# Weights of 128 columns for the inner product of a fused attention and feed-forward kernel

## The chip, the cores and the metric

The kernel runs on the 8 cores of one Trainium2 chip. Every core works on one of the 8 sequences and there is no traffic between them. The time of an execution is that of its slowest core, in microseconds (us) on the device. The kernel before takes 330.52 us (median of 3 runs, 329.42 to 330.74).

## The reference, cut to what matters

Per core, x is one sequence of T = 2048 tokens with D = 1024 features:

```python
logits = (x @ Wq + bq) @ (x @ Wk + bk).T        # causal: keys after the query masked
probs  = softmax(logits, over the QUERY axis) / 32
x = layernorm(x + x + probs @ (x @ Wv + bv))
s = x @ Win + bin_                              # M = 64 inner values of a token
h = relu(s[..., None] * W1 + b1)                # 16 hidden values for each of the 64
g = einsum('btmh,mh->btm', h, W2) + b2          # "the inner product", back to 64
x = layernorm(x + g @ Wout + bout)
```

## The kernel before, in words

**First half (to about 123 us).** V = x Wv (line 236), B = Wk Wq^T (line 283), small products with the biases (lines 315 to 339; the last of them signal the semaphore pU), the first quarter of K' = B x (line 353), and 128 narrow matmuls at line 366. Its weights wv, wkT and wqT lie at the right side of SBUF and are dead after pU. Then the same addresses hold xs (eight f32 tiles of x), HT and other buffers of the second half.

**Second half.** A loop over steps s = 0 to 11 and another over s = 12 to 16 with the order of every engine written out by hand. A step works on one key tile: scores (line 529, with a mask product at 534), the next part of K' (545, until s = 11), the product of V with the probabilities for tile s-1 in two halves of 512 columns (573), the 64 inner values of tile s-1 (557 and 561), and pieces of the feed-forward part of an earlier tile (s-3 in steps 3 to 11, s-2 from step 12, both tiles 8 and 9 in step 11):

- `ffn_t` (586, 587): the inner values, scaled by DVE into sb2 (line 734), are brought to the layout [two copies of 64 values, 128 tokens], twice: one copy in PSUM for DVE, one for ACT.
- relu: ACT makes 5 (line 912) and DVE 3 (line 751) of the 8 tiles of HT, [128 hidden values, 128 tokens].
- `ffn_g` (593): 8 matmuls sum over HT. The weights are slices of w2d, a table [128, 8 x 64] whose slice k holds W2 values on two stacked 64 x 64 diagonals; the result g_ps is 64 x 128. The group stands between the two halves of the V product, or behind them from step 11 on. It signals pG. `ffn_g_last` (616) does it for tile 15.
- `gev` (742): DVE adds b2 and writes gTs, bf16. In DVE's order it stands at the end of a step, behind the softmax scaling (705, 709, 716), until tile 8; tile 9 has its gev ahead of the residual sum of tile 10 (722).
- `ffn_o` (603): 2 matmuls of gTs with Wout, after gev has signalled; then `ffn_t` of the next tile follows on TensorE and `zpre` (757) on DVE.

The bias products at line 625 (3 matmuls with slices of w2d, one column each) stand at the head of the second half. Ahead of them TensorE waits for `sFfn` to reach 80, that is for five small loads: mask, ident, w2d, and two for wout.

**Loads.** POOL's queue issues casting f32-to-bf16 loads (xT, wkT, wqT, wvT, then the five above at lines 227 to 231); SP's queue issues plain ones. After pU, SP issues the first eight x tiles, 4 MB (line 949). Semaphores carry all order.

Of the kernel before, what the change touches and what calls it, by code (L numbers as in the profile page):

```python
# [7 lines left out]
BF16 = mybir.dt.bfloat16  # L8
# [6 lines left out]
M, INNER = 64, 16  # L15
# [11 lines left out]
BANK6, BANK7 = 6 * 512, 7 * 512  # L27
# [6 lines left out]
def big_slots():  # L34

    slot, n = {}, 0
    for s in range(LATE):
        for c in range(NCH[s]):
            slot["s", s, c] = n % 3
            n += 1  # L40
        slot["k", 4 + s] = n % 3
        n += 1
        if s >= 1:
            slot["r", s - 1] = n % 3
            n += 1
        if s >= 3:
            slot["o", s - 3] = n % 3
            n += 1
    slot["o", 9] = 2
    for s in range(LATE, NT + 1):  # L50
        if s < NT:
            slot["s", s, 0] = 2
        slot["r", s - 1] = s % 2
        slot["o", s - 2] = 2
    slot["o", 15] = 1
    return slot


SLOT = big_slots()
BASE = [0, 1024, 2048]  # L60


def build_nc(debug=False):
    nc = bass.Bass("TRN2", target_bir_lowering=False)

    def din(name, shape):
        return nc.dram_tensor(name, shape, F32, kind="ExternalInput").ap()
# [10 lines left out]
    bin_h = din("bin2", [128, 1])  # L78
    w1c_h = din("w1c", [128, 8])
    b1c_h = din("b1c", [128, 8])  # L80
    w2d_h = din("w2d", [128, 8 * M])
    b2c_h = din("b2c", [M, 1])
    wout_h = din("wout", [M, D])
    boutr_h = din("boutr", [1, D])
# [6 lines left out]
    def sbl(name, shape, dtype):  # L91
        return left.enter_context(nc.sbuf_tensor(name + "_sb", shape, dtype, side="left"))

    def sem(name):
        return sems.enter_context(nc.semaphore(name))

    ps = left.enter_context(nc.psum_tensor("ps", [128, 4096], F32))
# [9 lines left out]
    winc = sbl("winc", [128, NDC * M], BF16)  # L107
    winc2 = sbl("winc2", [128, NDC * M], BF16)
    WU = sbl("WU", [128, NDC * 65], BF16)
    w2d = sbl("w2d", [128, 8 * M], BF16)  # L110
    wout = sbl("wout", [M + 1, D], BF16)
    w1c = sbl("w1c", [128, 8], F32)
    b1c = sbl("b1c", [128, 8], F32)
# [5 lines left out]
    b1h = sbl("b1h", [128, 8], BF16)  # L119
# [47 lines left out]
    sCst, sFfn, sFb, sWin, sZst = sem("sCst"), sem("sFfn"), sem("sFb"), sem("sWin"), sem("sZst")  # L167
    sXs = [sem(f"sXs{k}") for k in range(NXS)]

    pV, pCs, pB, pW, pU, pK, pVw = (sem("pV"), sem("pCs"), sem("pB"), sem("pW"), sem("pU"),  # L170
                                    sem("pK"), sem("pVw"))
# [33 lines left out]
    with nc.Block() as block:  # L205
# [5 lines left out]
        @block.gpsimd  # L211
        def _(g):
            g.wait_ge(sX1[2], 16)
            for b, sXb in ((2, sX2), (3, sX3)):
                for k in range(4):
                    g.dma_start(out=xT3[:, 2 * k:2 * k + 2, b * 512:b * 512 + 512],
                                in_=xt4[b, :, 2 * k:2 * k + 2, :]).then_inc(sXb[k], 16)
            g.dma_start(out=bqkv[:, :], in_=bqkv_h).then_inc(sCst, 16)
            for kc in range(NDC):
                g.dma_start(out=wkT[:, kc * D:(kc + 1) * D],  # L220
                            in_=wkT_h[kc * 128:(kc + 1) * 128, :]).then_inc(sWk[kc], 16)
                g.dma_start(out=wqT[:, kc * D:(kc + 1) * D],
                            in_=wqT_h[kc * 128:(kc + 1) * 128, :]).then_inc(sWq[kc], 16)
            g.wait_ge(aX1, 8)
            g.dma_start(out=wvT.rearrange("p (c o) -> p c o", c=NDC),
                        in_=wvT_h.rearrange("(c p) o -> p c o", p=128)).then_inc(sWvT, 16)
            g.dma_start(out=mask[:, :], in_=mask_h).then_inc(sFfn, 16)
            g.dma_start(out=ident[:, :], in_=ident_h).then_inc(sFfn, 16)
            g.dma_start(out=w2d[:, :], in_=w2d_h).then_inc(sFfn, 16)
            g.dma_start(out=wout[0:M, :], in_=wout_h).then_inc(sFfn, 16)  # L230
            g.dma_start(out=wout[M:M + 1, :], in_=boutr_h).then_inc(sFfn, 16)

# [257 lines left out]
        def sbr(name, shape, dtype):  # L490
            return right.enter_context(nc.sbuf_tensor(name + "_sb", shape, dtype, side="right"))

        xs = sbr("xs", [128, NXS * D], F32)
        HT = sbr("HT", [128, 2 * D], BF16)
        junk = sbr("junk", [128, D], BF16)
        bst = sbr("bst", [128, 2, 12], F32)
        mv = sbr("mv", [128, 2, 2], F32)

# [7 lines left out]
        def sb_tok(it):  # L506
            return sb2[:, (it % 2) * 128:(it % 2 + 1) * 128]

        g_ps = ps[0:M, BANK7 + 128:BANK7 + 256]
        g15_ps = ps[0:M, BASE[SLOT["r", 15]]:BASE[SLOT["r", 15]] + 128]  # L510

        @block.tensor
        def _(t):
# [75 lines left out]
            def ffn_g(it):  # L589
                t.wait_ge(aH, NRA * (it + 1))  # L590
                t.wait_ge(vH, (8 - NRA) * (it + 1))
                for k in range(8):
                    ins = t.matmul(g_ps, w2d[:, k * M:(k + 1) * M],  # L593
                                   HT[:, (it % 2) * D + k * 128:(it % 2) * D + (k + 1) * 128],
                                   start=(k == 0), stop=(k == 7))
                ins.then_inc(pG, 1)
# [13 lines left out]
            def ffn_g_last(it):  # L610
                for n, k in enumerate((0, 5, 1, 6, 2, 7, 3, 4)):
                    if k < NRA:
                        t.wait_ge(aH, NRA * it + k + 1)
                    else:
                        t.wait_ge(vH, (8 - NRA) * it + k - NRA + 1)
                    ins = t.matmul(g15_ps, w2d[:, k * M:(k + 1) * M],
                                   HT[:, (it % 2) * D + k * 128:(it % 2) * D + (k + 1) * 128],
                                   start=(n == 0), stop=(n == 7))
                ins.then_inc(pG, 1)
# [2 lines left out]
            t.wait_ge(vSet, 2)  # L622
            t.wait_ge(vB1, 3)
            for k in range(NRA, 8):
                ins = t.matmul(ps[0:M, BANK7:BANK7 + 1], w2d[:, k * M:(k + 1) * M], b1h[:, k:k + 1],
                               start=(k == NRA), stop=(k == 7))
            ins.then_inc(pB2, 1)
            for s in range(LATE):
# [25 lines left out]
            for s in range(LATE, NT + 1):  # L654
# [7 lines left out]
                ffn_o(s - 2)  # L662
            ffn_t(15)
            ffn_g_last(15)
            ffn_o(15)

        @block.vector
        def _(v):
# [69 lines left out]
            def gev(it):  # L738
                v.wait_ge(pG, it + 1)
                if it >= 2:  # L740
                    v.wait_ge(pO, it - 1)
                v.tensor_scalar(gTs[0:M, (it % 2) * 128:(it % 2) * 128 + 128],
                                g15_ps if it == 15 else g_ps,
                                b2x[:, 0:1], None, ALU.add).then_inc(vG, 1)

            def vrelu(it):
# [61 lines left out]
            for s in range(LATE):  # L808
                if s >= 3:
                    vrelu(s - 3)  # L810
                if s >= 2:
                    resid(s - 2)
                if s >= 4:
                    zpre(s - 4)
                smax(s, 0)
                if s >= 2:
                    sev(s - 2)
                if NCH[s] == 2:
                    smax(s, 1)
                if s == LATE - 1:  # L820
                    gev(s - 3)
                if s >= 4:
                    norm2(s - 4)
                scale(s)
                if s == LATE - 1:
                    vrelu(s - 2)
                    zpre(s - 3)
                    gev(s - 2)
                elif s >= 3:
                    gev(s - 3)  # L830
# [142 lines left out]
def _host_layout(inputs):  # L973
    f32 = np.float32

    def get(name):
        return np.asarray(inputs[name], dtype=f32)

    def by_half(a):
        return a.reshape(M, 8, 2).transpose(2, 0, 1).reshape(128, 8)  # L980

    w2d = np.zeros((2, M, 8, M), dtype=f32)
    rows = np.arange(M)
    w2 = by_half(get("L0_ffn_W2")).reshape(2, M, 8)
    for hh in range(2):
        w2d[hh, rows, :, rows] = w2[hh]
    at = np.arange(128)
    d = {
        "wqT": get("L0_attn_Wq").T,
        "wkT": get("L0_attn_Wk").T,  # L990
        "wv": get("L0_attn_Wv").reshape(NDC, 128, 2, 512).transpose(2, 0, 1, 3),
        "wvT": get("L0_attn_Wv").T,
        "bqkv": np.concatenate([get("L0_attn_" + n).reshape(8, 128).T
                                for n in ("bq", "bk", "bv")], axis=1),
        "bvr": get("L0_attn_bv").reshape(1, D),
        "win": get("L0_ffn_Win").reshape(NDC, 128, M).transpose(1, 0, 2).reshape(128, NDC * M),
        "bin2": np.tile(get("L0_ffn_bin_").reshape(M, 1), (2, 1)),
        "w1c": by_half(get("L0_ffn_W1")),
        "b1c": by_half(get("L0_ffn_b1")),
        "w2d": w2d.reshape(128, 8 * M),  # L1000
        "b2c": get("L0_ffn_b2").reshape(M, 1),
        "wout": get("L0_ffn_Wout"),
        "boutr": get("L0_ffn_bout").reshape(1, D),
        "mask": np.where(at[None, :] >= at[:, None], f32(0.0), f32(-1e30)),
        "ident": np.eye(128, dtype=f32),
    }
    return {k: np.ascontiguousarray(a) for k, a in d.items()}
# [15 lines left out]
```

## Time and profile before

The profiled execution took 330.26 us, 0.26 us under the median. Its slowest core is core 2, with a span of 328.7 us from first to last instruction; 1.6 us lie around it.

| | |
|---|---|
| spans of the 8 cores | 326.2 to 328.7 us |
| TensorE matmul busy | 301.7 us (92%), 2020 instructions |
| TensorE weight load busy | 150.2 us (46%), 2053 |
| DVE busy | 157.2 us (48%) |
| ACT busy | 150.8 us (46%) |
| line 593 (`ffn_g`) | 120 loads, 120 matmuls, 15 groups |

Busy time is the sum of the durations of an engine's instructions. Matmuls are pipelined: the next starts before the last has ended, so the distance from start to start, not the duration of one, is what TensorE spends on it. PE is TensorE's matmul side, PEld its weight loads, which run beside matmuls where they can.

### The profile page before, as it was taken

The numbers are of one execution on the slowest core, as the hardware profiler recorded it, in microseconds if no ns is written. First come the engines' busy times: TensorE is split into PE (matmuls) and PEld (weight loads), VectorE is DVE, ScalarE is ACT, GpSimd is POOL, SyncE is SP. The second block draws the span as 40 slices with busy tenths as digits, with TensorE's granted clock in tenths as the row PEclk, the third lists the DMA queues.
The fourth block names the chain that finished last, engine by engine and source line by source line (L and its number), as shares of the span: only waits on it lengthen the run. The fifth ranks groups of instructions, "written<-read, shape, count | busy, mean of one in ns | idle before, by whom it ended". The sixth has DMA issues, their size and how long they took to land.

```text
span 328.7 us, 5851 instructions; the slowest of 8 cores (326.2 to 328.7 us)
## 1 busy us (share of the span) xinstructions
PE 301.7 (92%) x2020; PEld 150.2 (46%) x2053; DVE 157.2 (48%) x373; ACT 150.8 (46%) x327; POOL 18.7 (6%) x35
## 2 busy tenths in 40 slices
PE   3679999999999999999999999999999988999950
PEld 0224444444456474445444455445455444555420
DVE  1243334440011013346575775674664667666774
ACT  3366000000521333456657757756746766666650
POOL 0006960000000000000000000000000000000000
PEclk9979999999999999999999999999999999999975
DMA  7999999999500960000001131231132131111104
GB/s 166 324 341 246 159 164 164 162 155 168 76 2 27 271 216 2 0 2 1 0 2 67 63 129 66 64 128 68 64 131 102 47 108 65 67 63 67 48 30 180
DMA packets 16254, 34.54 MB, mean 105 GB/s; under 512 B 2465, under 2 KB 4641, under 8 KB 16226
## 3 DMA queue, kind: packets, MB, share of 16 engines
q1 hardware_dynamic: 10016, 25.44, 23.7%
q0 software_dynamic: 6208, 8.73, 18.0%
q8 instruction: 17, 0.28, 0.3%
q14 instruction: 11, 0.09, 0.1%
q10 hardware_dynamic: 2, 0.00, 0.0%
HBM read 34.50 MB, written 8.39 MB: 130 GB/s over the span
## 4 chain that ended last, share of the span: by engine, by line
PE 81%; DVE 7%; issue 4%; DMA 3%; SPq 3%; ACT 1%; DVEq 1%; ACTq 0%
PE ps L236 16%; PE ps L529 16%; PE ps L573 15%; PE ps L545 12%; PE ps L283 8%; PE ps L353 4%; DMA P_sb<-xt 3%; PE ps L603 2%; PE ps L593 2%; DVE xs_sb L722 1%; SPq L471 1%; PE ps L366 1%; SPq L473 1%; DVE HT_sb L751 1%; PE ps L557 1%
## 5 line engine op out<-in xcount | busy, mean ns | idle before, releaser
L236 PE MATMUL ps<-wv_sb,xT_sb 128*128 128x512 bf16 x251 | 60.2, 399 | 6.8 <-DVE xT_sb L385 4.9
L573 PE MATMUL ps<-V_sb,P_sb 128*128 128x512 bf16 x262 | 62.0, 380 | 0.9 <-issue 0.5
L529 PE MATMUL ps<-xT_sb,Kp_sb 128*128 128x512 bf16 (+3 forms) x312 | 60.6, 347 | 0.5 <-issue 0.2
L236 PEld LDWEIGHTS ps<-wv_sb,xT_sb 128*128 128x128 bf16 x256 | 25.4, 101 | 42.0 <-issue 15.2
L545 PE MATMUL ps<-xT_sb,B_sb 128*128 128x512 bf16 x188 | 43.2, 379 | 0.6 <-DVE xs_sb L722 0.3
L912 ACT ACTIVATE HT_sb<-ps,b1x_sb,w1c_sb 128x128 bf16<-128x128 f32 x80 | 29.6, 459 | 28.3 <-PE ps L587 28.3
L529 PEld LDWEIGHTS ps<-xT_sb,Kp_sb 128*128 128x128 bf16 x320 | 29.2, 98 | 27.1
L573 PEld LDWEIGHTS ps<-V_sb,P_sb 128*128 128x128 bf16 x272 | 25.6, 98 | 29.4
L462 ACT ACTIVATE B_sb<-ps 128x1024 bf16<-128x1024 f32 x8 | 7.9, 1026 | 62.7 <-PE ps L283 62.7
L391 DVE TENSOR_TENSOR V_sb<-ps,bvb_sb 128x512 bf16<-128x512 f32 x32 | 20.2, 684 | 33.0 <-PE ps L236 32.9
L865 ACT ACTIVATE P_sb<-ps,eb_sb 128x1024 bf16<-128x1024 f32 (+7 forms) x24 | 20.7, 862 | 19.1 <-DVE eb_sb L688 19.0
L545 PEld LDWEIGHTS ps<-xT_sb,B_sb 128*128 128x128 bf16 x192 | 18.5, 98 | 21.7 <-issue 0.6
L283 PE MATMUL ps<-wqT_sb,wkT_sb 128*128 128x512 bf16 x124 | 28.0, 379 | 0.2
L675 DVE TENSOR_REDUCE nm_sb<-ps 128x1 f32<-128x1024 f32 (+7 forms) x24 | 21.8, 910 | 12.1 <-PE ps L529 12.1
L440 ACT ACTIVATE Kp_sb<-ps,w_s_sb 128x512 bf16<-128x512 f32 x32 | 20.1, 680 | 14.5 <-PE ps L353 12.5
L751 DVE TENSOR_SCALAR HT_sb<-ps,w1c_sb,nb_sb 128x128 bf16<-128x128 f32 x48 | 16.8, 404 | 19.9 <-PE ps L587 19.9
L876 ACT ACTIVATE junk_sb<-xs_sb,nmean_sb 128x1024 bf16<-128x1024 f32 x15 | 17.2, 1148 | 13.2 <-DVE nmean_sb L726 13.2
L801 DVE TENSOR_SCALAR xs_sb<-xs_sb,nmean_sb,rstd_sb 128x1024 f32<-128x1024 f32 x15 | 12.1, 809 | 16.5 <-ACT rstd_sb L895 16.5
L757 DVE SCALAR_TENSOR_TENSOR xs_sb<-xs_sb,rstd_sb,ps 128x1024 f32<-128x1024 f32 x15 | 19.2, 1279 | 0.6 <-PE ps L603 0.6
L283 PEld LDWEIGHTS ps<-wqT_sb,wkT_sb 128*128 128x128 bf16 x128 | 12.2, 97 | 15.2 <-issue 1.2
L722 DVE SCALAR_TENSOR_TENSOR xs_sb<-xs_sb,ps 128x1024 f32<-128x1024 f32 x15 | 18.1, 1208 | 0.0
L889 ACT ACTIVATE junk_sb<-xs_sb,nmean_sb 128x1024 bf16<-128x1024 f32 x15 | 17.1, 1142 | 1.7 <-DVE nmean_sb L761 1.7
(108 smaller groups left out, 244.1 us busy)
## 6 DMA issues: line engine op xcount, KB each, us to landing
xs_sb<-x SPq DMA_DIRECT2D x16, 512.0 KB, 4.8
z<-xs_sb SPq DMA_DIRECT2D x15, 512.0 KB, 2.8
Kp_sb<-wv SPq DMA_DIRECT2D x16, 256.0 KB, 8.5
P_sb<-xt SPq DMA_DIRECT2D x16, 256.0 KB, 9.3
xT_sb<-xt POOLq DMA_DIRECT2D x8, 256.0 KB, 11.0
wkT_sb<-wkT POOLq DMA_DIRECT2D x8, 256.0 KB, 23.9
wqT_sb<-wqT POOLq DMA_DIRECT2D x8, 256.0 KB, 24.6
P_sb<-wvT POOLq DMA_DIRECT2D x1, 2048.0 KB, 44.5
```

Of the source, the lines that this page charges most:

```text
L236: return t.matmul(ps[:, k * 1024 + vt * 512:k * 1024 + vt * 512 + 512], xT[:, kc * T + tt * 128:kc * T + tt * 128 + 128], wv[:, kc * D + v ...
L283: return t.matmul(ps[:, o:o + 512], wkT[:, kc * D + dc * 128:kc * D + dc * 128 + 128], wqT[:, kc * D + h * 512:kc * D + h * 512 + 512], st ...
L391: v.tensor_tensor(V3[:, tt, vt * 512:vt * 512 + 512], pair(n % 4)[:, vt * 512:vt * 512 + 512], bvb[:, vt * 512:vt * 512 + 512], ALU.add).t ...
L440: a.activation(Kp[:, oc * T + nt * 512:oc * T + nt * 512 + 512], ps[:, k * 1024 + h * 512:k * 1024 + h * 512 + 512], AF.Identity, bias=w_s ...
L529: ins = t.matmul(ps[:, BASE[k] + s0:BASE[k] + s0 + sw], Kp[:, kc * T + jc * 128:kc * T + jc * 128 + 128], xT[:, kc * T + i0 + s0:kc * T + ...
L545: ins = t.matmul(ps[:, k * 1024 + h * 512:k * 1024 + h * 512 + 512], B[:, kc * D + oc * 128:kc * D + oc * 128 + 128], xT[:, kc * T + nt * ...
L573: ins = t.matmul(ps[:, k * 1024 + vt * 512:k * 1024 + vt * 512 + 512], P[:, o:o + 128], V[:, jc * VS + vt * 512:jc * VS + vt * 512 + 512], ...
L675: v.tensor_reduce(dst[:, jc:jc + 1], ps[:, b:b + w], AX.X, ALU.max, negate=True).then_inc(vMax, 1)
L722: v.scalar_tensor_tensor(xsl(it), xsl(it), 2.0, pair(SLOT["r", it]), ALU.mult, ALU.add, accum_out=ysum[:, it:it + 1]).then_inc(vY, 1)
L751: v.tensor_scalar(HT[:, (it % 2) * D + k * 128:(it % 2) * D + (k + 1) * 128], s2_ps, w1c[:, k:k + 1], nb1[:, k:k + 1], ALU.mult, ALU.max). ...
L865: a.activation(P[:, off:off + w], ps[:, b:b + w], AF.Exp, bias=eb[:, 2 * jc + c:2 * jc + c + 1], scale=1.0, accum_out=S_s[:, 2 * jc + c:2 ...
L912: a.activation(HT[:, (it % 2) * D + k * 128:(it % 2) * D + (k + 1) * 128], st_ps, AF.Relu, bias=b1x[:, k:k + 1], scale=w1c[:, k:k + 1]).th ...
```

## The change

The table has slices of 128 columns in place of 64: W2's diagonals stand in columns 0 to 63 and again in 64 to 127. The matmuls of lines 593, 616 and 625 take 128 columns and write 128 partitions of PSUM; the readers still take the first 64. The table moves from the left side of SBUF to the right one, where the first half's weights were, and so its load leaves its place in POOL's queue and stands behind a wait for pU.

```diff
-    w2d_h = din("w2d", [128, 8 * M])
+    w2d_h = din("w2d", [128, 8 * 128])
...
-    w2d = sbl("w2d", [128, 8 * M], BF16)
...
             g.dma_start(out=ident[:, :], in_=ident_h).then_inc(sFfn, 16)
-            g.dma_start(out=w2d[:, :], in_=w2d_h).then_inc(sFfn, 16)
             g.dma_start(out=wout[0:M, :], in_=wout_h).then_inc(sFfn, 16)
...
+        w2d = sbr("w2d", [128, 8 * 128], BF16)
...
-        g_ps = ps[0:M, BANK7 + 128:BANK7 + 256]
-        g15_ps = ps[0:M, BASE[SLOT["r", 15]]:BASE[SLOT["r", 15]] + 128]
+        g_ps = ps[:, BANK7 + 128:BANK7 + 256]
+        g15_ps = ps[:, BASE[SLOT["r", 15]]:BASE[SLOT["r", 15]] + 128]
+
+        @block.gpsimd
+        def _(g):
+            g.wait_ge(pU, 1)
+            g.dma_start(out=w2d[:, :], in_=w2d_h).then_inc(sFfn, 16)
...
-                    ins = t.matmul(g_ps, w2d[:, k * M:(k + 1) * M],
+                    ins = t.matmul(g_ps, w2d[:, k * 128:(k + 1) * 128],
...
-                                g15_ps if it == 15 else g_ps,
+                                (g15_ps if it == 15 else g_ps)[0:M, :],
...
-    w2d = np.zeros((2, M, 8, M), dtype=f32)
+    w2d = np.zeros((2, M, 8, 2 * M), dtype=f32)
...
         w2d[hh, rows, :, rows] = w2[hh]
+        w2d[hh, rows, :, M + rows] = w2[hh]
```

Lines 616 and 625 change their slices as line 593 does.

## Rows read from the trace of the kernel before

**Rows 1.** The page, part 4: the chain that ended last, by engine.

```profile
PE 81%; DVE 7%; issue 4%; DMA 3%; SPq 3%; ACT 1%; DVEq 1%; ACTq 0%
```

**Rows 2.** Groups by line and form, whole span: count, busy us and mean ns, idle.

```profile
L593 PEld LDWEIGHTS ps<-HT_sb,w2d_sb 128*64 128x64 bf16 x120 | 7.1, 109 | 6.4 <-issue 6.4
L561 PEld LDWEIGHTS ps<-V_sb,P_sb 128*128 128x128 bf16 x136 | 5.1, 98 | 0.0
...
L573 PE MATMUL ps<-V_sb,P_sb 128*128 128x512 bf16 x262 | 62.0, 380 | 0.9 <-issue 0.5
```

**Rows 3.** Timeline of PE, steps 14 and 15: start us, length us of the merged piece.

```profile
290.41 3.19 PE L573 MATMUL ps<-V_sb,P_sb 128*128 128x512 bf16 x14
293.53 0.63 PE L593 MATMUL ps<-HT_sb,w2d_sb 128*64 128x128 bf16 x8
294.10 0.41 PE L557 MATMUL ps<-winc_sb,xT_sb 128*128 128x64 bf16 x8
...
295.59 3.18 PE L573 MATMUL ps<-V_sb,P_sb 128*128 128x512 bf16 x14
298.61 0.61 PE L529 MATMUL ps<-xT_sb,Kp_sb 128*128 128x128 bf16 x8
299.06 0.22 PE L534 MATMUL ps<-mask_sb,ident_sb 128*128 128x128 bf16 x1
```

**Rows 4.** Timeline of PE, the head of the second half.

```profile
118.70 4.29 PE L366 MATMUL ps<-WU_sb,xT_sb 128*128 128x65 bf16 x128
122.92 0.26 PE L625 MATMUL ps<-b1h_sb,w2d_sb 128*64 128x1 bf16 x3
123.33 1.68 PE L529 MATMUL ps<-xT_sb,Kp_sb 128*128 128x512 bf16 x7 [0.16 <-issue]
```

**Rows 5.** Timeline of DVE: gev of tiles 0, 2, 4, 5, 12.

```profile
165.66 0.34 DVE L742 TENSOR_SCALAR gTs_sb<-ps,b2x_sb 64x128 bf16<-64x128 f32 x1 [0.48 <-PE ps L593]
...
190.62 0.34 DVE L742 TENSOR_SCALAR gTs_sb<-ps,b2x_sb 64x128 bf16<-64x128 f32 x1
...
214.86 0.34 DVE L742 TENSOR_SCALAR gTs_sb<-ps,b2x_sb 64x128 bf16<-64x128 f32 x1
226.58 0.34 DVE L742 TENSOR_SCALAR gTs_sb<-ps,b2x_sb 64x128 bf16<-64x128 f32 x1
...
294.34 0.34 DVE L742 TENSOR_SCALAR gTs_sb<-ps,b2x_sb 64x128 bf16<-64x128 f32 x1 [0.57 <-PE ps L593]
```

**Rows 6.** Timeline of PE: ffn_o of the same five tiles.

```profile
166.47 0.60 PE L603 MATMUL ps<-wout_sb,gTs_sb 65*128 65x512 bf16 x2
...
191.22 0.59 PE L603 MATMUL ps<-wout_sb,gTs_sb 65*128 65x512 bf16 x2 [0.26 <-DVE gTs_sb L742]
...
215.63 0.60 PE L603 MATMUL ps<-wout_sb,gTs_sb 65*128 65x512 bf16 x2
...
227.73 0.60 PE L603 MATMUL ps<-wout_sb,gTs_sb 65*128 65x512 bf16 x2
...
294.94 0.59 PE L603 MATMUL ps<-wout_sb,gTs_sb 65*128 65x512 bf16 x2
```

**Rows 7.** Timelines of DVE and PE: first DVE work of a step, and tile 15's ffn_t.

```profile
179.66 1.05 DVE L751 TENSOR_SCALAR HT_sb<-ps,w1c_sb,nb_sb 128x128 bf16<-128x128 f32 x3 [1.14 <-PE ps L587]
...
308.27 0.22 PE L586 MATMUL ps<-ident_sb,sb_sb 128*128 128x128 bf16 x1 [0.26 <-DVE sb_sb L734]
```

**Rows 8.** DMA issues in windows: KB each, median us from issue to landing.

```profile
xs_sb<-x SPq DMA_DIRECT2D x8, 512.0 KB, 9.3
...
xT_sb<-xt POOLq DMA_DIRECT2D x1, 256.0 KB, 7.4
```

**Rows 9.** Windows: length, busy of PE, PEld, DVE, ACT, POOL, then clock, DMA share, GB/s.

```profile
108.00:112.00 4.00, 4.00 (x20) 1.77 (x19) 0.00 (x0) 1.27 (x2) 0.00 (x0) 1.00 0.97 223
...
120.00:123.00 3.00, 3.00 (x95) 2.94 (x92) 1.17 (x4) 0.23 (x1) 0.00 (x0) 1.00 0.33 127
...
312.00:317.00 5.00, 2.87 (x40) 1.83 (x40) 3.46 (x9) 2.01 (x8) 0.00 (x0) 1.00 0.14 54
317.00:328.00 11.00, 1.99 (x7) 0.65 (x6) 6.94 (x13) 2.85 (x8) 0.00 (x0) 0.50 0.38 143
```

More of the change, by code:

```diff
@@ L615, in ffn_g_last @@
                         t.wait_ge(vH, (8 - NRA) * it + k - NRA + 1)
-                    ins = t.matmul(g15_ps, w2d[:, k * M:(k + 1) * M],
+                    ins = t.matmul(g15_ps, w2d[:, k * 128:(k + 1) * 128],
                                    HT[:, (it % 2) * D + k * 128:(it % 2) * D + (k + 1) * 128],
@@ L624, in _ @@
             for k in range(NRA, 8):
-                ins = t.matmul(ps[0:M, BANK7:BANK7 + 1], w2d[:, k * M:(k + 1) * M], b1h[:, k:k + 1],
+                ins = t.matmul(ps[:, BANK7:BANK7 + 1], w2d[:, k * 128:(k + 1) * 128], b1h[:, k:k + 1],
                                start=(k == NRA), stop=(k == 7))
@@ L999, in _host_layout @@
         "b1c": by_half(get("L0_ffn_b1")),
-        "w2d": w2d.reshape(128, 8 * M),
+        "w2d": w2d.reshape(128, 8 * 128),
         "b2c": get("L0_ffn_b2").reshape(M, 1),
```

## The prediction, made before the changed kernel was run

> **What bounds the kernel now.** I read the chain of waits first: TensorE's matmuls hold 81% of it and DVE 7% [rows 1]. So most of the span is TensorE's own work, and what shortens that counts, except where a step ends with DVE. The grouped lines come next. The change touches three lines; line 593 has 120 of their 131 matmuls. A weight load of 64 columns is recorded at 109 ns and one of 128 columns at 98 ns: the narrow one is longer. And 6.4 us of idle time stands on the load side ahead of line 593 [rows 2], 0.43 us for each of the 15 groups, where line 561, with wide weights, has none. To see what this costs the matmul side I put two pieces of the PE timeline side by side, both 8 matmuls with a moving operand of 128 columns behind a run of the V product; one has narrow weights, the other wide ones [rows 3]:
>
> - Entry. The narrow group starts at 293.53, 0.07 us before the recorded end of the matmul ahead of it (290.41 + 3.19 = 293.60). The wide one starts at 298.61, 0.16 us before that end (298.77). Since the last matmul is of the same kind in both, the narrow group comes 0.09 us later.
> - Inside. 0.63 against 0.61 us from first start to last end: 0.02 us more.
> - Exit. From the first start to the next line: 0.57 us (294.10 - 293.53) against 0.45 us (299.06 - 298.61). So 0.12 us more, 0.02 of it inside, 0.10 behind the last matmul.
>
> The cost of narrow weights is thus not in the steady step but at both borders of a group: 0.11 us ahead of its signal pG and 0.10 us behind it, 0.21 us in all. The waits that stand at the group's head don't explain the entry: line 625 shows the same without relu results to wait for. It starts 0.07 us before the end of the piece ahead of it (122.92 against 122.99), whose matmuls follow one another every 0.03 us and so should be left about 0.16 us before their end [rows 4].
>
> One rule bears on this. The Trainium skill (page "TensorE: Matmul & The Clock Gate", section "Weight-path perf modes") says that a fast weight load is on when the number of weights is 128 and the type isn't FP32. By that rule the new slices get it; the trace agrees so far as 98 ns is less than 109, though it does not show the factor of about 2 that the page gives as measured.
>
> **The change, part by part.**
>
> *Line 593, 15 groups, 0.21 us each on TensorE: 3.15 us of matmul side.* What of it reaches the end depends on what releases `ffn_o` in each step. gTs starts at 190.62 and `ffn_o`, which was waiting, at 191.22, so `ffn_o` can start 0.60 us after gTs has [rows 5, 6]. I add 0.60 to each gTs and compare:
>
> - Tile 0: ready at 166.26, started at 166.47. TensorE is 0.21 us behind the release, and gTs itself waited for the group (0.48 us idle ahead of it), so it moves 0.11 us too. The whole 0.21 us counts.
> - Tiles 1 to 3, shown by tile 2: ready at 191.22, started at 191.22. gTs did not wait for the group; it stands behind DVE's own queue. That queue began with relu, released by `ffn_t` of the step before (1.14 us of idle ahead of it, [rows 7]), so DVE and ACT close a loop from `ffn_t` to `ffn_o` that has no part in line 593. The faster group only makes TensorE wait longer: 0.
> - Tile 4: ready at 215.46, started at 215.63. 0.17 us counts, then DVE is late.
> - Tile 5: ready at 227.18, started at 227.73, 0.55 us of room. Tiles 6 to 8 have more. 4 x 0.21 = 0.84 us.
> - Tiles 9, 11, 12 and 13, shown by tile 12: ready at 294.94, started then, but gTs waited 0.57 us for the group. The part ahead of pG counts, 0.11 us, and the exit is lost in the wait: 4 x 0.11 = 0.44 us. For tile 9 what is released is the residual sum behind gev, which is the same shift.
> - Tile 10: as tile 2, 0.
> - Tile 14: from 308.27 the end is set by tile 15's normalisation, which waits for DVE [rows 7]; its group lies beside that: 0.
>
> Sum 0.21 + 0.17 + 0.84 + 0.44 = 1.66 us. Ends: 0 if the border cost is no matter of the width; 3.15 us if every wait at gTs moved along.
>
> *Line 616, tile 15.* Its 8 matmuls wait for the relus one by one, and its gev stands behind DVE's `zpre` of tile 14: 0. If that cover were gone, its borders would give the 0.21 us of one group.
>
> *Line 625.* It leaves 0.09 us at the entry. The next piece is shown from 123.33 with 7 matmuls and 0.16 us of "issue" ahead: the record of the first of eight is missing, and with 0.22 us for one (3.18 less the 0.38 us of a single one, over 13, [rows 2, 3]) it began at 123.11. From 122.92 that is 0.19 us for three matmuls which the row ahead shows possible at 0.03 each [rows 4]: 0.10 us more. Gain 0.19 us, all on the chain, if the table is there. Ends 0 and 0.19.
>
> *The load.* It leaves POOL's queue ahead of wout's two, which then land a little earlier than needed; nothing waits there. It comes back as one issue on POOL behind pU, at about 105.1, twice as large (128 x 1024 elements, 256 KB as bf16). What stands behind POOL's wait is this load alone. TensorE needs it at 122.92 [rows 4], 17.8 us later. The nearest row is the first casting load of the kernel, also 256 KB, issued on POOL while SP's transfers filled the engines: 7.4 us from issue to landing [rows 8]. So I expect it at 112.5, 10 us early. It competes with SP's eight x tiles, 9.3 us at the median [rows 8] and a DMA share of 0.97 from 108 to 112 [rows 9]. They get slower by its half megabyte, some 2 us at the 223 GB/s of that row. The first is used by the residual sum of tile 0, far behind. Value 0. Upper end: served behind all eight tiles. Their transfers end in the window 120 to 123, whose share has fallen to 0.33 [rows 9]; the load would land between about 124 and 127, if it first began then, and TensorE stands 1 to 4 us.
>
> *The wider output.* 128 partitions in place of 64, 131 matmuls, no more columns and no other reader: 0. The rows of 128 x 128 products at line 529 bound it, 0.45 us for eight. Buffers on the left side move by 1 KB: 0, and no row speaks of that.
>
> *The tail.* From 317 on the clock is at 0.50 (1.2 GHz), after 5 us in which TensorE was busy for 2.87 [rows 9]. The last `ffn_o` and what follows come 1.9 us earlier. If the fall keeps its distance, nothing changes. If it stays at 317, one or two matmuls of 0.38 us run at 2.4 GHz in place of the 0.6 that they took: up to 0.3 us of gain, and as much loss if it comes a stretch earlier. Value 0, ends -0.3 and +0.3.
>
> **Sum.** 1.66 + 0.19 = 1.85 us. The profiled execution took 330.26 us, so 328.41; it stood 0.26 us under the median, so the median becomes 328.7 us.
>
> **The rivals.**
>
> *The borders are not of the width* (a switch of operands or PSUM bank costs them). For it: 98 against 109 ns is a small step. Against it: the wide groups of rows 3 switch too, and line 625 has the entry cost with other operands. Result 330.5, no change.
>
> *All of it counts.* DVE's and ACT's loop might shrink with less waiting elsewhere, and the tail's clock might help: 3.15 + 0.19 + 0.3 = 3.6 us, 326.9. Against it: tiles 1 to 3 and 10 have DVE behind its own queue, in rows that have no word of line 593. A half of it, 327.7, is more likely than the whole.
>
> *The table comes late.* The mechanism: the casting load is served behind the x tiles and TensorE stands at the wait for sFfn with all of the second half behind it. At 124 it costs 1.1 us and leaves 0.8 of the gain, 329.8. It decides from 124.8, where the gain is used up; at 127 it costs 4.1 us less 1.85, so 332.8, and a fall of the clock on top if the stand is long enough. Against it: 7.4 us beside full engines. For it: the landing of a casting load against plain ones issued at the same moment is not in this trace.
>
> *The wide load is the dearer one.* In this kernel: 120 loads of twice the width, at worst 0.11 us more each if none hides, 13 us, so 343. Against it are the rows: a wide load takes 98 ns and eight of them pass in 0.45 us. By the Trainium skill (same page, section "LDWEIGHTS") the load time is the number of columns over 1.2, which would be 53 ns more for each load, 6.4 us over 120; the trace disagrees, as 64 columns take longer than 128 here.
>
> **How the numbers follow.** The forecast has 0.62; its own range is 328.0 to 329.5, from one loop more or less counting (0.2 to 0.4 us), the tail and a median's scatter (the three runs before spread 1.3 us). No change has 0.13, more than 1.85 us 0.13, the late table 0.10 (a third of it beyond the gain), the dear load 0.02. The range for 8 in 10 is 327.3 to 330.8. Half a per cent, about what a measurement of this kernel can tell from no change, is 1.65 us, so the border is at 328.87, only 0.2 us over the forecast. Faster: 0.6 of the forecast's 0.62 and all of the 0.13, 0.50. Slower (over 332.2): 0.05. The rest, 0.45, is within.
>
> **What would show it.** Each group of line 593 followed after 0.45 and not 0.57 us, and begun 0.16 us before the end of the piece ahead; the idle time of 6.4 us on the load side gone. The waits at line 603 for tiles 1 to 3, 10 and 14 longer by 0.2 us. Line 625 begun without a wait, the table landed near 112. The forecast is wrong if the step of the group stays, if gTs of tiles 1 to 3 comes earlier against `ffn_t` of the step before, or if TensorE stands near 123.

## The result and the profile after

The changed kernel takes 329.46 us (median of 13 runs, 328.48 to 330.87) against 330.74 us for the kernel before, measured beside it. The ratio is 0.9955, with a 95% interval of 0.9938 to 0.9973: 1.5 us less, 0.9 to 2.1. The forecast was 1.85 us. A second sample gave 0.9959 (0.9944 to 0.9973). Now and then an execution takes over 1.5% longer, with a lower granted clock on the cores of one die or of both (of the 13 of the kernel before one took 386.91 us), and such executions stand in no ratio and no mean here. The lines of the kernel file moved: 366 is now 364, and every later line of the second half has 4 more (593 is 597, 603 is 607, 616 is 620, 625 is 629, 573 is 577, 529 is 533, 557 is 561, 561 is 565, DVE's 742 is 746).

Three views of the changed kernel: the instructions of line 597 (for those of before see [rows 2]), who waited for whom, and the chain by engine (before in [rows 1]):

```profile
L597 PEld LDWEIGHTS ps<-HT_sb,w2d_sb x120: 95/98/98, 166.6 to 312.5; 128*128 128x128 bf16 x120
L597 PE MATMUL ps<-HT_sb,w2d_sb x120: 216/219/219, 166.8 to 312.6; 128*128 128x128 bf16 x120
...
PEld ps L597 <- issue: 0.4, 1, 0.4
...
PE 77%; DVE 9%; issue 4%; DMA 3%; SPq 2%; ACT 2%; DVEq 1%; ACTq 0%
```

The first two rows give min, median and max in ns, the third the idle time in us, how many times and the longest. The loads take 98 ns in place of 109. The idle time on the load side, 6.4 us in 15 groups, is down to 0.4 us at one. TensorE's share of the chain fell by 4 points and DVE's rose by 2. The timeline of PE around one group, with the wide group of another line behind it, as in [rows 3]:

```profile
290.97 3.19 PE L577 MATMUL ps<-V_sb,P_sb 128*128 128x512 bf16 x14
294.00 0.61 PE L597 MATMUL ps<-HT_sb,w2d_sb 128*128 128x128 bf16 x8
294.44 0.40 PE L561 MATMUL ps<-winc_sb,xT_sb 128*128 128x64 bf16 x8
...
296.04 3.18 PE L577 MATMUL ps<-V_sb,P_sb 128*128 128x512 bf16 x14
299.05 0.61 PE L533 MATMUL ps<-xT_sb,Kp_sb 128*128 128x128 bf16 x8
299.50 0.22 PE L538 MATMUL ps<-mask_sb,ident_sb 128*128 128x128 bf16 x1
```

The group begins 0.16 us before the recorded end of the piece ahead (294.16), lasts 0.61 us and is followed after 0.44 us. It can't be told from line 533's any more. The head and the end of the second half, for both kernels on core 2 (the kernel before first, its head is in [rows 4]):

```profile
318.90 1.01 PE L603 MATMUL ps<-wout_sb,gTs_sb 65*128 65x512 bf16 x2 [0.86 <-DVE gTs_sb L742]
```

```profile
121.82 3.35 PE L364 MATMUL ps<-WU_sb,xT_sb 128*128 128x65 bf16 x99
125.01 0.21 PE L629 MATMUL ps<-b1h_sb,w2d_sb 128*128 128x1 bf16 x3
...
319.23 1.01 PE L607 MATMUL ps<-wout_sb,gTs_sb 65*128 65x512 bf16 x2 [0.89 <-DVE gTs_sb L746]
```

From the first bias product to the last `ffn_o` it was 318.90 - 122.92 = 195.98 us and is 319.23 - 125.01 = 194.22 us. I call this the stretch below. It is a better measure than the whole time: over the eight cores of the kernel before it spans 195.99 to 196.03 us and with the change 194.19 to 194.28 on seven of them (the eighth is the open point below), while what lies ahead of it differs by 3 to 4 us from core to core in both kernels (the last matmul of line 366 or 364 starts between 120.7 and 125.0). Most of that comes from the clock in the first 30 us: in the changed kernel the cores 0 and 6, which kept 1.00 there, begin line 629 at 122.2 and 121.4, and core 2, whose granted clock was 0.50 (1.2 GHz) from 19.3 to 26.1, after 6.8 us in which TensorE was busy for 3.4, begins it at 125.0. The group at 629 also starts 0.16 and not 0.07 us before the end of the piece ahead (125.01 against 125.17), another 0.09 us. In sum 1.76 + 0.09 = 1.85 us.

Cut at the starts of `ffn_t`, core 2, in us:

| part of the stretch | before | after | difference | forecast |
|---|---|---|---|---|
| head to ffn_t of tile 0 | 32.01 | 31.89 | -0.12 | -0.10 |
| with ffn_o of tile 0 | 11.97 | 11.80 | -0.17 | -0.21 |
| tiles 1, 2, 3 | 12.31, 12.44, 12.12 | 12.31, 12.44, 12.13 | +0.01 | 0 |
| tile 4 | 12.30 | 12.12 | -0.18 | -0.17 |
| tiles 5 to 8 | 12.10, 12.13, 12.18, 9.72 | 11.88, 11.91, 11.96, 9.49 | -0.89 | -0.84 |
| tile 9 | 9.82 | 9.75 | -0.07 | -0.11 |
| tile 10 | 9.48 | 9.48 | 0 | 0 |
| tiles 11, 12, 13 | 8.81, 8.81, 9.16 | 8.69, 8.69, 9.05 | -0.35 | -0.33 |
| tile 14 and the last ffn_o | 7.06, 3.57 | 7.05, 3.57 | -0.01 | 0 |

### The profile page after: what moved, and what is told of

It is laid out like the page before. It is cut to its first block, busy times and chain, and to the rows that moved or that the text cites. A ratio compares the mean times of both kernels' runs of the same rounds, so it can differ in the third digit from the quotient of the medians.

```text
span 328.3 us, 5852 instructions; the slowest of 8 cores (324.8 to 328.3 us)
## 1 busy us (share of the span) xinstructions
PE 299.6 (91%) x2020; PEld 151.0 (46%) x2053; DVE 157.2 (48%) x373; ACT 150.5 (46%) x327; POOL 18.7 (6%) x35
## 4 chain that ended last, share of the span: by engine, by line
PE 77%; DVE 9%; issue 4%; DMA 3%; SPq 2%; ACT 2%; DVEq 1%; ACTq 0%
PE ps L234 16%; PE ps L577 15%; PE ps L533 14%; PE ps L549 11%; PE ps L281 8%; PE ps L351 4%; DMA P_sb<-xt 3%; PE ps L607 2%; DVE xs_sb L726 2%; PE ps L597 2%; DVE HT_sb L755 1%; SPq L469 1%; PE ps L364 1%; DVE xs_sb L761 1%; SPq L471 1%
## 5 line engine op out<-in xcount | busy, mean ns | idle before, releaser
L234 PE MATMUL ps<-wv_sb,xT_sb 128*128 128x512 bf16 x251 | 61.0, 403 | 7.7 <-DVE xT_sb L383 5.9
L679 DVE TENSOR_REDUCE nm_sb<-ps 128x1 f32<-128x1024 f32 (+7 forms) x24 | 21.8, 910 | 11.8 <-PE ps L533 11.8
```

The source lines that it names most:

```text
L234: return t.matmul(ps[:, k * 1024 + vt * 512:k * 1024 + vt * 512 + 512], xT[:, kc * T + tt * 128:kc * T + tt * 128 + 128], wv[:, kc * D + v ...
L679: v.tensor_reduce(dst[:, jc:jc + 1], ps[:, b:b + w], AX.X, ALU.max, negate=True).then_inc(vMax, 1)
```

## The experiments

Each ratio is to the kernel before, with its 95% interval; stretches are of core 2, or a range over the eight cores.

**1. The place and the late load alone.** The changed kernel with slices of 64 columns:

```diff
-        w2d = sbr("w2d", [128, 8 * 128], BF16)
+        w2d = sbr("w2d", [128, 8 * M], BF16)
```

> The place and the late load alone: slices of 64 columns, at the right side of SBUF, loaded behind pU. Theory (the gain is the borders of narrow weights): no gain, ratio to the kernel before 1.000 within 0.003; line 593's groups keep 0.57 us to the next line and the stretch from line 625 to the last ffn_o stays at 196.0 us; the table (half as large as in the changed kernel) lands 5 to 10 us after its issue, before TensorE asks. Rival (the gain comes from the place or from the loads' order): ratio 0.995 and a stretch near 194.2 us.

Ratio 0.9993 (0.9976 to 1.0009), stretch 195.98 to 196.02 us. The borders are back, and the idle time of the loads too:

```profile
L597 PEld LDWEIGHTS ps<-HT_sb,w2d_sb x120: 106/110/110, 167.2 to 314.5; 128*64 128x64 bf16 x120
```

So place and order of the loads give nothing, and the 1.76 us of the stretch is the width's. The table, half as large here, landed 5.4 to 11.0 us after its issue.

**2. The width without the late load.** The table takes the place of bvb, which is dead after the last V tile.

```diff
-        w2d = sbr("w2d", [128, 8 * 128], BF16)
+        w2d = bvb
...
-            g.wait_ge(pU, 1)
+            g.wait_ge(vV, 32)
```

> The width without the late load: slices of 128 columns in the place of bvb, which is dead after the last V tile, so that the table is asked for at about 71 us and not beside the x tiles at 105. Theory: the late load costs nothing, so this is the changed kernel again: ratio 0.995, stretch from line 625 to the last ffn_o 194.2 us, and x tiles landing 1 to 3 us earlier with no one waiting for them. Rival (the late load costs what the forecast was short of, or disturbs the head of the second half, as the 1.0 us that one core lost there): ratio 0.993 or less, and no core with a longer first step.

Ratio 0.996 (0.9946 to 0.9974), stretch 194.15 to 194.32 us. The table landed at 89 to 92 us. The time is that of the changed kernel: the late load costs nothing that this can tell.

**3. Slices of 96 columns.** Lines 620 and 629 and the output change in the same way.

```diff
-                    ins = t.matmul(g_ps, w2d[:, k * 128:(k + 1) * 128],
+                    ins = t.matmul(g_ps, w2d[:, k * 128:k * 128 + 96],
```

> Slices of 96 columns (the first 96 of each 128), output 96 partitions. Theory (a load of fewer than 128 columns is of another kind, which can't be taken ahead across the border): the border costs are back in full, 0.57 us or a little more from the first start of a group to the next line, stretch 196.0 to 196.5 us, ratio 1.000. Rival (the cost shrinks in step with the missing columns): half of it, 0.51 us and 195.1 us, ratio 0.9975.

Both theories missed. Ratio 0.9937 (0.9922 to 0.9952), stretch 194.30 to 194.39 us. The groups and loads of line 597 (timeline of PE, then the grouped line):

```profile
292.48 0.61 PE L597 MATMUL ps<-HT_sb,w2d_sb 128*96 128x128 bf16 x8
292.92 0.40 PE L561 MATMUL ps<-winc_sb,xT_sb 128*128 128x64 bf16 x8
...
L597 PEld LDWEIGHTS ps<-HT_sb,w2d_sb 128*96 128x96 bf16 x120 | 8.6, 123 | 3.3 <-issue 0.4
```

A load of 96 columns takes 123 ns, longer than one of 64 (109) or 128 (98), and still the group is followed after 0.44 us. So the length of a load is not what the borders cost: it hides beside matmuls of 128 columns. It shows mainly at line 629, whose matmuls have one column; they follow one another after 0.045 us in place of 0.025, and that makes the head 0.05 us longer.

**4. Narrow and wide in turn.**

```diff
                 for k in range(8):
-                    ins = t.matmul(g_ps, w2d[:, k * 128:(k + 1) * 128],
+                    n = M if k in (1, 3, 5) else 128
+                    ins = t.matmul(g_ps[0:n, :], w2d[:, k * 128:k * 128 + n],
```

> In each group of ffn_g the slices 1, 3 and 5 are narrow (64 columns), the others wide: three narrow runs in a group in place of one. Theory (each change of width costs, about 0.09 us in and 0.10 out): a group lasts 0.45 + 3 x 0.19 = 1.0 us to the next line; of 0.57 us more than in the changed kernel all counts at tiles 0, 4 to 9 and 11 to 13 (10 x 0.57), and what the wait at ffn_o leaves at tiles 1, 2 and 3 (0.2, 0.1 and 0.45), in sum 6.4 us more: stretch near 200.6 us, ratio 1.015. Rival (the cost is one of the group's head and tail): a group of 0.45 to 0.57 us, ratio 0.995 to 1.000.

Ratio 1.015 (1.0121 to 1.0179), stretch 201.3 to 201.4 us on six cores; two had 203.8 and 203.9. Of their 2.4 to 2.5 us some 0.6 to 0.7 is a stand at the head, that is a time in which TensorE does nothing, and I come back to it. The other 1.7 us is the clock: on these two it was granted at 0.50 for 3.4 us (from 272.2 and 271.7), just behind a wait of 1.25 us for DVE that all eight cores have, and the part of tile 9 took 12.11 in place of 10.42 us.

```profile
295.86 1.28 PE L598 MATMUL ps<-HT_sb,w2d_sb 128*128 128x128 bf16 x8
296.98 0.40 PE L561 MATMUL ps<-winc_sb,xT_sb 128*128 128x64 bf16 x8
```

(From 597 on the lines of this kernel are one further.) A group lasts 1.12 us to the next line, 0.67 us more for three narrow runs, 0.22 for each. The cost belongs to every change between 64 columns and more, in both directions, wherever it stands. The stretch grew by 7.2 us where 6.4 were expected, as each change costs a little more here than 0.19.

**5. Slices of 65 columns.** As experiment 3, with 65 for 96.

> Slices of 65 columns, one more than before the change. The slices of 96 had no border cost though their loads are longer (123 ns recorded), so the first theory (full 128 needed) is gone. New theory: 64 columns are a half of the array and such a load is handled as another shape, whose change waits for what runs; 65 is past it. Groups of 0.45 us to the next line, entry 0.22 us behind the last V matmul, stretch from line 625 to the last ffn_o 194.3 us, ratio 0.995. Rival (the border cost is one of narrowness and sets in somewhere between 64 and 96): 0.57 us, 196.0 us, ratio 1.000.

Ratio 0.9937 (0.9917 to 0.9958), stretch 194.21 to 194.26 us. The timeline of PE and the grouped loads:

```profile
291.54 0.61 PE L597 MATMUL ps<-HT_sb,w2d_sb 128*65 128x128 bf16 x8
291.99 0.40 PE L561 MATMUL ps<-winc_sb,xT_sb 128*128 128x64 bf16 x8
...
L597 PEld LDWEIGHTS ps<-HT_sb,w2d_sb x120: 108/112/112, 165.3 to 311.3; 128*65 128x65 bf16 x120
```

One column more than before, a load that is no shorter (112 ns against 109), and the whole gain is there. The cost sets in between 65 and 64, at half of the array.

**6. Half of the rows.** The changed kernel with 64 rows in place of 65 at `ffn_o`; the bias row of Wout is left out.

```diff
-                                   gTs[:, (it % 2) * 128:(it % 2 + 1) * 128],
-                                   wout[:, vt * 512:(vt + 1) * 512], start=True, stop=True)
+                                   gTs[0:M, (it % 2) * 128:(it % 2 + 1) * 128],
+                                   wout[0:M, vt * 512:(vt + 1) * 512], start=True, stop=True)
```

> The changed kernel with 64 rows in place of 65 in the products of line 607 (ffn_o): the bias row of Wout is left out. If the border cost belongs to a half of the array in either direction, rows too, each of the 16 ffn_o groups now pays about 0.09 us in and 0.10 out, nearly all on the chain (ffn_o releases ffn_t and zpre): up to 3 us more than the changed kernel, stretch 196.5 to 197.2 us, ratio 1.003. If it belongs to the columns alone, this is the changed kernel again: 194.2 us, ratio 0.995.

Ratio 1.0002 (0.9987 to 1.0017), stretch 196.03 to 196.11 us: 1.87 us more than the changed kernel. The timelines of PE at tile 5, here and in the changed kernel:

```profile
226.01 0.40 PE L565 MATMUL ps<-V_sb,P_sb 128*128 128x64 bf16 x8
226.34 0.60 PE L607 MATMUL ps<-wout_sb,gTs_sb 64*128 64x512 bf16 x2
226.88 0.23 PE L590 MATMUL ps<-ident_sb,sb_sb 128*128 128x128 bf16 x1
```

```profile
228.91 0.40 PE L565 MATMUL ps<-V_sb,P_sb 128*128 128x64 bf16 x8
229.14 0.60 PE L607 MATMUL ps<-wout_sb,gTs_sb 65*128 65x512 bf16 x2
229.58 0.22 PE L590 MATMUL ps<-ident_sb,sb_sb 128*128 128x128 bf16 x1
```

The entry is later by 0.10 us (0.33 against 0.23 from the start of line 565's piece) and the exit by 0.10 us (0.54 against 0.44), with one row less. Rows do what columns do, and since these matmuls write 128 partitions either way, it isn't the width of the output. It is less than the 2.3 to 3.0 us expected: cut by tile as in the table, tiles 5 to 8 lose 0.20 to 0.21 us each and tiles 1, 2, 3 and 10, where `ffn_o` waits for DVE and the entry hides in that wait, only 0.09 to 0.10.

The Trainium skill (page "TensorEngine Tiling (Array Packing)", section "Key Properties") says that changing the tiling mode, not just the tile, drains the TensorE, and it counts 128 x 64 and 64 x 128 among the modes. Experiments 3 to 6 agree, with about 0.2 us for a change there and back. The traces show the edge and its price; no row names a mode, so that a drain is what costs the 0.2 us is argued and not shown.

**7. DVE's place for gev, on both kernels.** The forecast said that at tiles 1, 2, 3 and 10 the gain is lost because gTs stands behind DVE's scaling. Two kernels move it ahead:

```diff
                     norm2(s - 4)
+                if s in (4, 5, 6):
+                    gev(s - 3)
                 scale(s)
...
-                elif s >= 3:
+                elif s >= 3 and s not in (4, 5, 6):
                     gev(s - 3)
...
                 norm2(s - 4)
+                if s == LATE:
+                    gev(s - 2)
                 if s < NT:
                     scale(s)
-                    gev(s - 2)
+                    if s > LATE:
+                        gev(s - 2)
```

> The kernel before, with gev of tiles 1, 2, 3 and 10 ahead of DVE's softmax scaling in its step. Theory (DVE's queue, not the group, sets ffn_o there): gTs then starts 0.81 us behind the start of the group, and ffn_o moves up by the wait that it has: 0.33, 0.43, 0.07 and 0.69 us, 1.5 in sum: stretch from line 625 to the last ffn_o 194.5 us, ratio 0.9954. Rival (the scaling, now later by one gev, holds up the V product of the next step): 196 us or more.

Ratio 0.9954 (0.9938 to 0.9969), stretch 194.48 to 194.51 us.

> The changed kernel with the same move of gev. Theory (the gain of the width was swallowed at these four tiles by the wait for DVE): the moves give 0.56, 0.66, 0.31 and 0.81 us there, 2.3 in sum, 0.8 more than on the kernel before, which is 4 groups of 0.21: stretch 191.9 us, ratio 0.988. Rival (the borders are hidden there anyway and the two gains only add): 194.2 less 1.5, 192.7 us, ratio 0.991.

Ratio 0.9883 (0.9863 to 0.9903), 327.11 us, stretch 191.89 to 191.98 us. Tile 2 of the changed kernel, and below it with the move (timelines of PE and DVE):

```profile
190.47 0.61 PE L597 MATMUL ps<-HT_sb,w2d_sb 128*128 128x128 bf16 x8
...
192.43 0.34 DVE L746 TENSOR_SCALAR gTs_sb<-ps,b2x_sb 64x128 bf16<-64x128 f32 x1
...
193.03 0.59 PE L607 MATMUL ps<-wout_sb,gTs_sb 65*128 65x512 bf16 x2 [0.49 <-DVE gTs_sb L746]
```

```profile
186.49 0.61 PE L597 MATMUL ps<-HT_sb,w2d_sb 128*128 128x128 bf16 x8
...
187.28 0.34 DVE L746 TENSOR_SCALAR gTs_sb<-ps,b2x_sb 64x128 bf16<-64x128 f32 x1 [0.31 <-PE ps L597]
...
188.39 0.60 PE L607 MATMUL ps<-wout_sb,gTs_sb 65*128 65x512 bf16 x2
```

In the changed kernel gTs starts 1.96 us behind the group without having waited for it, and `ffn_o` waits for gTs. With the move it is 0.79 us and `ffn_o` doesn't wait. The move alone gives 1.5 us, on top of the width 2.3: the 0.8 us between them is what the four groups had lost.

**8. A late table, for its price.**

```diff
-            g.wait_ge(pU, 1)
+            g.wait_ge(pK, 4)
```

> The changed kernel with the table's load behind the last product of the first quarter of K' (pK 4) and not behind pU, about 14 us later, so some 4 us before TensorE asks for it at line 629. It prices the rival of a late table. From issue to landing the load took 7 to 12 us in the changed kernel while x tiles moved; fewer are left now, so 4 to 7 us: TensorE stands 1 to 4 us at line 629 and the stretch behind it stays 194.2 us. Time 329.2 plus 1 to 4 us, ratio 1.000 to 1.008, most likely 1.003; if the stand lowers the clock (0.5 granted behind it) 1 to 2 us more. The rival (a casting load waits for all x tiles first) gives 5 us and more of standing, ratio over 1.010.

Ratio 1.0065 (1.0038 to 1.0092). The timeline of PE, core 2:

```profile
122.50 0.21 PE L629 MATMUL ps<-b1h_sb,w2d_sb 128*128 128x1 bf16 x3 [0.92 <-DMA w2d_sb<-w2d]
122.73 1.89 PE L533 MATMUL ps<-xT_sb,Kp_sb 128*128 128x512 bf16 x8
```

The load took 4.1 to 5.0 us from issue to landing, and line 629 started 1.1 to 2.0 us behind the last matmul of line 364. The stretch behind it stayed at 194.3 to 194.5 us on seven cores (196.05 on one). The stand is priced by that. Core 3, with the longest stand, pays for it twice: TensorE was busy for 0.88 us from 123.0 to 125.7, the granted clock was 0.51 from 125.7 to 129.2, and eight matmuls of line 533 took 3.02 us in place of 1.89. The timed runs are 3.6 us above the changed kernel's (1.0065 against 0.9955), 2 us more than the stand. The clock is in these 2 us too: the mean span of a core is 329.4 against 326.3 us, at a mean granted clock of 0.976 against 0.979, which is about 1 us of the 3.1. With 1.6 us for the stand and 0.15 for the slower start behind it, about 0.4 us is left open.

**9. The moved gev and the early load together, and the changed kernel again beside it.** The kernel of experiment 7 with the wide slices and the moved gev, with the table in bvb's place as in experiment 2.

> The moved gev of tiles 1, 2, 3 and 10, the wide slices, and the table in bvb's place, loaded at about 71 us. Theory (late load harmless, only its risk is gone): the run with the moved gev and the late load again, stretch 191.9 us, ratio 0.988, no core with a stand of 1 us near 124 us, x tiles landed by 123. Rival (the late load cost something in the timed runs): 0.986 or less.

Ratio 0.9886 (0.9869 to 0.9902), 326.75 us, stretch 191.85 to 191.93 us. No core stood near 124 us. It is no faster than with the late load.

> The changed kernel once more, on the chip of the run beside it. Both theories: stretch from line 629 to the last ffn_o 194.2 us on most cores, ratio 0.9945, which is 1.85 of 330.7 us; a stand of about 1 us near 124 us on no core or one. If the ratio comes out near 0.9955 again on a second sample, the start or the late load takes back 0.3 us.

Ratio 0.9959 (0.9944 to 0.9973), stretch 194.14 to 194.23 us on all eight cores, none with a stand.

## Why the prediction was right, and where it was off

- *The borders of the narrow groups, 0.21 us each.* Right in place and size: the group now starts 0.09 us earlier against the piece ahead and is followed after 0.44 to 0.45 us and not 0.57. Experiments 1, 3, 4 and 5 show that it is the width, and that it comes with each change between 64 columns and more.
- *Why narrow weights cost it.* The prediction took the Trainium skill's rule of the fast load, 128 columns, for support. The effect isn't that one. Slices of 65 columns load in 112 ns and have the whole gain, and slices of 96 load in 123 ns. What counts is whether more than half of the array's columns (or rows) are used. The rule gave the right sign for this change by luck, since 128 is past both edges, and would have given the wrong answer for 96.
- *Which groups count.* Each line of the table above has the sign and, within 0.05 us, the size of the forecast. Tiles 1 to 3 and 10 gave nothing, for the reason named: the wait ahead of `ffn_o` grew by what the group had saved (at tile 2 from 0.26 us in [rows 6] to 0.49 in the row of experiment 7). Experiment 7 gives it back.
- *Line 625.* 0.19 us forecast. The entry gave 0.09 and the head 0.12.
- *The load.* 7.4 us from issue to landing was expected; it took 7.2 (core 6) to 11.8 us (core 2, the row below), and was 5 us early at the latest. The 7.4 was the right shape of row but the low end. The last x tile landed at 122.3 to 126.7 and before at 119.3 to 124.7, and no one waited for it. The DMA issues from 104 to 110 us in the changed kernel:

```profile
w2d_sb<-w2d POOLq DMA_DIRECT2D x1, 256.0 KB, 11.8
```

- *The tail.* From the last `ffn_o` to the end it is 9.28 us before and 9.27 after, medians of eight cores. Nothing gained or lost, as taken; but in the second sample it is 9.59, for a reason that isn't shown.
- *The sum.* 1.85 us forecast, 1.85 in the trace, 1.5 in the first timed comparison and 1.35 in the second. Both intervals reach to 1.85 (the second only just). A time is that of the slowest of eight cores, and in 9 of the 13 executions of the changed kernel that core had a granted clock of 0.970 or 0.971, as core 2 of the profile with its 6.8 us at 0.50; in the kernel before it was that low in 1 of 55. The mean over all cores, from first to last instruction, shows more of the gain: 326.3 us, against 328.05 to 328.22 in four samples of the kernel before, is 1.7 to 1.9 us less, and in the second sample it is 1.6 less. These samples were not all taken side by side, but they make it likely that what the ratio lacks of 1.85 lies mostly in which core was slowest. Whether the change has a part in those lower clocks is open: with 96 and 65 columns, at nearly the same stretch and the same place of the table, the slowest core had such a clock in one of nine executions, and the ratio was 0.9937.

**An open point.** In the profiled execution core 4 of the changed kernel stood once at the head:

```profile
123.30 0.21 PE L629 MATMUL ps<-b1h_sb,w2d_sb 128*128 128x1 bf16 x3
123.59 0.59 PE L533 MATMUL ps<-xT_sb,Kp_sb 128*128 128x512 bf16 x2
125.04 1.25 PE L533 MATMUL ps<-xT_sb,Kp_sb 128*128 128x512 bf16 x5 [0.86 <-issue]
```

It waited for nothing that the profile shows, and the granted clock stayed at 1.00. Its stretch was 195.25 us, 1.0 more than the others'. Two cores of experiment 4 had such a stand too, and none of the kernel before, of the other experiments or of the second sample. On core 4 a transfer of instructions that started at 118.9 to 121.4 us on the other cores started at 122.5, with x tiles still moving; on the two cores of experiment 4 it started at 121.6 and 122.1, on the others at 118.1 to 121.3. The order in time speaks for a wait for these instructions: on all three cores the fourth matmul of line 533 starts 2.44 to 2.53 us after that transfer, and on no core of any run sooner. The transfer had started 0.8 to 1.1 us ahead of line 629 (630 in experiment 4) on these three, and 1.75 us or more ahead on all the others. What made it late isn't shown; a longer burst of loads is a guess. With the change it was one core of sixteen.

## What to carry to other kernels

Look for matmuls whose weights use half of the array, 64 columns or 64 rows (fewer weren't tried here), between matmuls that use more: each change costs about 0.1 us, and one more column or row beyond 64, here a doubled one, takes it away at no price, as long as the moving side is long enough to hide the load. Then ask at each such place who releases the next step, since at 4 of 15 groups here the order of DVE's queue swallowed the gain; moving one small DVE instruction ahead of a long one was worth nearly as much as the whole change. A gain of this size is better read from a stretch inside the trace, the same on all cores within 0.1 us, than from whole times that scatter by 1 us and more.

## What the runs showed of the hardware

- The recorded time of a weight load grows from 64 to 96 columns and is shortest at 128: 109 ns for 64, 112 for 65, 123 for 96, 98 for 128. Beside matmuls of 128 columns none of them shows.
- Going from 128 to 64 columns and back, or from 128 to 64 rows, costs 0.19 to 0.22 us at 2.4 GHz, about half at each border; going to 65 or 96 columns costs nothing beside matmuls of 128 columns.
- A casting load of 256 KB landed 4.1 to 5.0 us after its issue when few other transfers were left, and 7.2 to 11.8 us in the changed kernel, where it was issued together with 4 MB of others. It did not wait for all of them: on core 2 it landed at 119.6 and the last of the others at 126.7.
- A stand of 1.8 us on TensorE was followed by 3.5 us at a granted clock of 0.51 on one core of eight (experiment 8), which cost 1.7 us more than on the others; stands of 0.9 to 1.5 us on the other seven were not.
- At the head of the second half TensorE never reached the fourth matmul of line 533 less than 2.44 us after an instruction transfer had started, over 104 core traces, and in the three that stood there it went on after 2.44 to 2.53 us.
